# Straight code in place of loops, and a second layer that reads x1 in the on-chip buffer

### What does this kernel compute?

```python
x = x + _L0_xattn_ref(_layernorm(x), ctx, ctx, ...)   # l2-normed q and k, softmax, layer norm on the result
x = x + _L0_ffn_ref(_layernorm(x), weight)            # Hadamard, 4-bit levels per row, ternary weight
x = x + _L1_xattn_ref(_layernorm(x), ctx, ...)        # clipped scores, softmax
x = x + _L1_ffn_ref(_layernorm(x), W1, b1, W2, b2)    # ternary W1, gelu, ternary W2
```

### What was edited?

All loops are written out: `steps` emits all 19 steps and `steps_b` all 8 groups one after the other, and so does the store at the end, with constants for all semaphore values and addresses. In layer 1 the statistics and the normalise read tq, as soon as the sums are there, and write to xn[1] as before. The fetch of x1 into xn[1] is gone; x1 is still stored, and the fetch into X[1] now waits for that store itself. Before the rounding overwrites tq it waits, beside the store of x1, for the normalise that reads tq. An assertion keeps the normalise of layer 1 ahead of the rounding in the list; the list itself is the same.

```diff
-def steps(eng, emit, chain=None):
-    base = [[0] * 8] * 2
-    def alone(active, i):
-        uses, counts = plan(active, base, None)
-        emit(active, i, i % 2, uses)
-        return plus(base, counts)
-    for i in range(3):
-        base = alone(ALL[:i + 1], i)
...
-    with eng.Fori(0, (B - 4) // 2) as r:
...
-        for odd in range(2):
-            uses = plan(ALL, plus(base, both, odd), [[since[n] for n in x] for x in both])[0]
-            emit(ALL, 2 * r + (4 + odd), odd, uses)
...
+def steps(emit):
     base = [[0] * 8] * 2
+    for i in range(B + len(ALL) - 1):
+        active = [part for n, part in enumerate(ALL) if 0 <= i - n < B]
+        uses, counts = plan(active, base)
         emit(active, i, i % 2, uses)
+        base = plus(base, counts)
...
-            with eng.Fori(1, pairs - 1) as r:
...
-                for slot in range(2):
-                    step_b(2 * r + slot, slot, r, True)
...
+        def steps_b(step_b):
+            for n in range(B // GB):
+                step_b(n, n % 2, n // 2, n + 1 < B // GB)
...
@@ all_read
-            last = {u.bank: u.read_at for u in uses}
-            if len(last) > 1:
-                last = {n: value if isinstance(value, int) else eng.lower_val(value) for n, value in last.items()}
-            for n, value in last.items():
+            for n, value in {u.bank: u.read_at for u in uses}.items():
                 eng.wait_ge(read[n], value)
...
@@ SyncE: fetch, load_front
+                    sp.wait_ge(x1_stored.sem, x1_stored.at(b))
                     sp.dma_start(X[1], batch(x1d, b)).then_inc(res_loaded[1].sem, 16)
...
                     sp.dma_start(tiles(cT_raw[1]), batch(ctxd, b)).then_inc(ctx_fetched.sem, 16)
-                    sp.wait_ge(x1_stored.sem, x1_stored.at(b))
-                    sp.dma_start(xn[1], batch(x1d, b)).then_inc(x_loaded[1].sem, 16)
...
@@ ScalarE: normalise, round
-                            normalised(f"A{l}", xn[l][:, k, :], xn[l][:, k, :], k, xn_ready[l].sem)
+                            normalised(f"A{l}", xn[l][:, k, :], (xn[0], tq)[l][:, k, :], k, xn_ready[l].sem)
...
                             act.wait_ge(x1_stored.sem, x1_stored.at(b - 1))
+                            act.wait_ge(xn_ready[1].sem, xn_ready[1].at(b - 1))
...
@@ VectorE: stats
-                        dve.wait_ge(x_loaded[l].sem, x_loaded[l].at(b))
+                        source, ready = ((xn[0], x_loaded), (tq, x1_ready))[l]
+                        dve.wait_ge(ready.sem, ready.at(b))
                         for k in range(NT):
-                            ln_stats(f"A{l}", xn[l][:, k, :], k, stats_A[l].sem)
+                            ln_stats(f"A{l}", source[:, k, :], k, stats_A[l].sem)
```

More of the change, by code:

```diff
@@ L67, in __init__ @@
     def __init__(self, eng, sem):
-        self.eng, self.sem, self.n, self.offset = eng, sem, 0, 0
+        self.eng, self.sem, self.n = eng, sem, 0
     def __call__(self, ins):
@@ L72, in __call__ @@
         self.n += 1
-        self.eng.wait_ge(self.sem, self.offset + self.n)
+        self.eng.wait_ge(self.sem, self.n)
 ORDER = ("0021312111112210000002010100001110011011100131330003333101033333031133113113102113331133312322102323"
@@ L234, in kept_apart @@
     places = [[TASKS.index(task) for task in x] for x in APART]
-    return all(b < c or d < a for a, b, c, d in places)
+    return all(b < c or d < a for a, b, c, d in places) and \
+        TASKS.index(("normalise", 1)) < TASKS.index(("round", 0, 0))
 assert kept_apart()
@@ L253, in __init__, with plan @@
         self.bank, self.filled_at, self.free_at, self.read_at = bank, filled_at, free_at, read_at
-def plan(active, base, offset):
+def plan(active, base):
     count = [[0] * 8, [0] * 8]
@@ L266, in plan, with plus @@
         filled, read = (base[k][n] + count[k][n] for k in range(2))
[L267 to L270, removed]
+        uses[name] = Use(n, filled, read - 1, read)
     return uses, count
-def plus(base, counts, times=1):
-    return [[a + times * n for a, n in zip(x, y)] for x, y in zip(base, counts)]
-def steps(eng, emit, chain=None):
+def plus(base, counts):
+    return [[a + n for a, n in zip(x, y)] for x, y in zip(base, counts)]
+def steps(emit):
     base = [[0] * 8] * 2
-    def alone(active, i):
-        uses, counts = plan(active, base, None)
+    for i in range(B + len(ALL) - 1):
+        active = [part for n, part in enumerate(ALL) if 0 <= i - n < B]
+        uses, counts = plan(active, base)
         emit(active, i, i % 2, uses)
-        return plus(base, counts)
-    for i in range(3):
-        base = alone(ALL[:i + 1], i)
[L290 to L293, removed]
-    with eng.Fori(0, (B - 4) // 2) as r:
-        if chain:
-            chain.offset = r * (2 * per)
-        since = {n: r * (2 * n) for n in sorted({n for x in both for n in x})}
-        for odd in range(2):
-            uses = plan(ALL, plus(base, both, odd), [[since[n] for n in x] for x in both])[0]
-            emit(ALL, 2 * r + (4 + odd), odd, uses)
[L301 to L306, removed]
+        base = plus(base, counts)
 def xattn_ffn(nc, t):
@@ L441, in batch @@
         def batch(d, b):
-            return d[b] if isinstance(b, int) else d[bass.ds(b, 1)].rearrange("a p t d -> p (a t) d")
+            return d[b]
         filled = [sem(f"bank{n}_filled") for n in range(8)]
@@ L462, in signals @@
             return [Signal(sem(f"{name}_{l}"), k) for l, k in enumerate(per_batch)]
-        x_loaded = signals("x_loaded", 16, 16)
+        x_loaded = Signal(sem("x_loaded"), 16)
         ctx_loaded = Signal(sem("ctx_loaded"), 16)
@@ L515, in later @@
         def later(eng, s, value):
-            if not isinstance(value, int) or value > 0:
+            if value > 0:
                 eng.wait_ge(s, value)
@@ L522, in g_lo_wait @@
             later(eng, g_lo[f % 2], s * (FC // 2) + f // 2 + 1)
-        def steps_b(step_b, eng, chain=None):
-            pairs = B // GB // 2
-            per = 0
-            for slot in range(2):
-                n = chain.n if chain else 0
-                step_b(slot, slot, 0, True)
-                per += chain.n - n if chain else 0
-            with eng.Fori(1, pairs - 1) as r:
-                if chain:
-                    chain.offset = (r - 1) * per
-                for slot in range(2):
-                    step_b(2 * r + slot, slot, r, True)
[L537 to L541, removed]
+        def steps_b(step_b):
+            for n in range(B // GB):
+                step_b(n, n % 2, n // 2, n + 1 < B // GB)
         def cols(a, s, k):
@@ L586, in beside @@
         def beside(i, task, *plans):
-            return [plan[task] if isinstance(i, int) and i == step and task in plan else None for step, plan in plans]
+            return [plan[task] if i == step and task in plan else None for step, plan in plans]
         split_at = (0, {("stats", 0): 0, ("normalise", 0): 1, ("split_ctx", 0, NT - 1): 2, ("split_x", 0, NT - 1): 3})
@@ L626, in load @@
                     sp.dma_start(Xb[slot][:, g * NT:(g + 1) * NT, :], batch(x2d, s * GB + g)).then_inc(xb_loaded[slot], 16)
-            sp.dma_start(xn0, batch(xd, 0)).then_inc(x_loaded[0].sem, 16)
+            sp.dma_start(xn0, batch(xd, 0)).then_inc(x_loaded.sem, 16)
             load_w(0)
@@ L642, in fetch @@
             def fetch(l, b):
-                later_batch = not (isinstance(b, int) and b == 0)
+                later_batch = b > 0
                 if l == 0:
@@ L653, in fetch @@
                         sp.wait_ge(x2_stored.sem, x2_stored.at(b - 1))
+                    sp.wait_ge(x1_stored.sem, x1_stored.at(b))
                     sp.dma_start(X[1], batch(x1d, b)).then_inc(res_loaded[1].sem, 16)
             def load_front(l, b, active, use):
-                later_batch = not (isinstance(b, int) and b == 0)
+                later_batch = b > 0
                 if l == 0 and later_batch:
                     sp.wait_ge(qk_hi[0].sem, qk_hi[0].at(b - 1))
-                    sp.dma_start(xn[0], batch(xd, b)).then_inc(x_loaded[0].sem, 16)
+                    sp.dma_start(xn[0], batch(xd, b)).then_inc(x_loaded.sem, 16)
                     sp.dma_start(CT, batch(cd, b)).then_inc(ctx_loaded.sem, 16)
@@ L667, in load_front @@
                     sp.dma_start(tiles(cT_raw[1]), batch(ctxd, b)).then_inc(ctx_fetched.sem, 16)
-                    sp.wait_ge(x1_stored.sem, x1_stored.at(b))
-                    sp.dma_start(xn[1], batch(x1d, b)).then_inc(x_loaded[1].sem, 16)
             def step(active, i, odd, use):
-                if isinstance(i, int) and i == B:
+                if i == B:
                     sp.wait_ge(p_hi[0].sem, p_hi[0].at(B - 2))
@@ L691, in step @@
                     elif kind == "fetch":
-                        if isinstance(i, int) and i == 1:
+                        if i == 1:
                             sp.wait_ge(bias_lo, len(bias_names))
@@ L695, in step @@
                         fetch(l, b)
-                        if isinstance(i, int) and i == B and l == 0:
```

(48 more changed lines are left out.)

### What did one profiled run look like?

The page is one execution under the profiler, slowest core; times in us unless marked ns, Lnnn a source line. Parts: engine busy times, 40 slices in busy tenths (PEclk is TensorE's granted clock), DMA queues, the critical chain, the costliest instruction groups (busy, mean ns, idle before and its releaser), DMA issues. The chain is left out here.

```text
span 1970.5 us, 49738 instructions
## 1 busy us (share of the span) xinstructions
PE 1760.1 (89%) x18714; PEld 1068.9 (54%) x18714; DVE 1242.5 (63%) x2454; ACT 1051.9 (53%) x1954; POOL 909.3 (46%) x1038
## 2 busy tenths in 40 slices
PE   4578899999999999999999999677748999999998
PEld 2345566665665665666666566454444444444443
DVE  4445687785876877778578687685593444444432
ACT  4546658667685685875868658453352222222221
POOL 1335548456484573854747548362252222122221
PEclk9689999999999999999999999878768999999999
DMA  4211211302112022021120211332130100111100
GB/s 171 100 38 42 90 39 64 101 2 102 51 52 102 7 96 79 25 100 40 65 99 3 102 39 64 138 107 94 49 130 32 43 22 22 43 43 43 43 22 22
DMA packets 48656, 124.36 MB, mean 63 GB/s; under 512 B 5644, under 2 KB 9868, under 8 KB 47384
## 3 DMA queue, kind: packets, MB, share of 16 engines
q1 hardware_dynamic: 46104, 112.64, 16.6%
q0 software_dynamic: 2304, 8.39, 1.1%
HBM read 81.17 MB, written 31.46 MB: 57 GB/s over the span
## 5 line engine op out<-in xcount | busy, mean ns | idle before, releaser
L795 POOL TENSOR_TENSOR arena<-arena 128x512 f16<-128x512 f32 x512 | 560.2, 1117 | 229.4 <-ACT arena L951 229.1
L943 ACT ACTIVATE arena<-psum 128x512 f32<-128x512 f32 x512 | 311.9, 616 | 129.7 <-PE psum L1463 72.1
L951 ACT ACTIVATE arena<-arena 128x512 f16<-128x512 f32 x512 | 331.0, 655 | 0.8 <-PE psum L1498 0.8
L993 ACT ACTIVATE arena<-psum,arena 128x512 f32<-128x512 f32 x128 | 88.1, 688 | 360.7 <-PE psum L1515 360.7
L1331 PE MATMUL psum<-arena 128*128 128x512 f16 x672 | 262.3, 390 | 10.5 <-DVE arena L1076 5.6
L1332 PE MATMUL psum<-arena 128*128 128x512 f16 x672 | 259.8, 387 | 0.0
L1335 PE MATMUL psum<-arena 128*128 128x512 f16 x672 | 259.0, 385 | 0.0
L1525 PE MATMUL psum<-arena 128*128 128x512 f16 x1024 | 242.1, 378 | 8.1 <-DVE arena L1268 7.5
L1515 PE MATMUL psum<-arena 128*128 128x512 f16 x1024 | 243.3, 380 | 1.4 <-DVE arena L1256 1.4
L825 POOL TENSOR_TENSOR arena<-arena 128x512 f16<-128x512 f32 x64 | 73.0, 1140 | 360.0 <-DVE arena L1263 360.0
L1263 DVE CAST arena<-arena 128x512 f16<-128x512 f32 x128 | 72.4, 566 | 251.4 <-ACT arena L993 251.3
(11 more groups left out here) (120 smaller groups left out, 3355.4 us busy)
## 6 DMA issues: line engine op xcount, KB each, us to landing
arena<-x_scratch SPq DMA_DIRECT2D x48, 512.0 KB, 4.3
arena<-in_x SPq DMA_DIRECT2D x32, 512.0 KB, 5.0
arena<-in_L_ffn_W SPq DMA_DIRECT2D x16, 1024.0 KB, 5.3
arena<-arena SPq DMA_DIRECT2D x16, 512.0 KB, 6.7
x_scratch<-arena POOLq DMA_DIRECT2D x16, 512.0 KB, 3.1
x_scratch<-arena SPq DMA_DIRECT2D x16, 512.0 KB, 3.0
out<-arena SPq DMA_DIRECT2D x16, 512.0 KB, 3.6
arena<-in_ctx SPq DMA_DIRECT2D x16, 384.0 KB, 4.8
```

The source lines that it names most:

```text
L795: gp.tensor_tensor(pl[l][:, h % NP, :], pf[l][:, h % NF, :], ph[l][:, h % NP, :], ALU.subtract).then_inc(p_lo[l].sem, 1)
L943: sc.activation(pf[l][:, h % NF, :], bank(u.bank), ACT.Exp, scale=SCALE / (QS * QS) if l == 0 else SCALE).then_inc(read[u.bank], 1)
L951: sc.activation(ph[l][:, h % NP, :], pf[l][:, h % NF, :], ACT.Copy).then_inc(p_hi[l].sem, 1)
```

### How fast was the old version?

| | |
|---|---|
| time, median of 3 | 1971.31 us |
| the profiled execution: time, span | 1972.32 us, 1970.5 us |
| TensorE busy | 1760.1 us (89%) |
| VectorE busy | 1242.5 us (63%) |
| ScalarE busy | 1051.9 us (53%) |
| GpSimd busy | 909.3 us (46%) |
| granted TensorE clock, mean | 0.946 |
| instructions counted | 49738 |
| moved by DMA | 124.36 MB, 3.34 MB of it instructions |

### What was predicted before the run?

TensorE was taken to set the pace in the full steps, busy 959.81 of 1000 us. Gains of 25 (pauses), 8 (clock) and 3 us (x1) summed to 36 us, so about 1936 us, range 1914 to 1956.

### Did it help?

Change in run time: -1.5%.

The changed kernel takes 1941.53 us, median of four runs (1939.42 to 1943.18), against 1970.82 us before: a ratio of 0.9851, 95% interval 0.9834 to 0.9868. That is 29.3 us less, inside the forecast range and 5.5 us above the forecast time.

A forecast was written before the change was run, and what follows sets the result against it.

The forecast's parts named there:

- 25 us of pauses: Full steps, 200 to 1200 us, and just behind: straight code removes TensorE's waits without a releaser, 25 us, all on the path.
- 8 us of clock: Full steps: granted clock is 0.97 in hundreds with a pause; about 15 us of full speed, half counted, 8 us.
- 3 us for x1: Last steps, where not all parts run: reading x1 in place removes a store and a fetch before the statistics, 3 us.
- the last 4.4 us: Behind the stretch of full steps: two more TensorE waits without a releaser, 4.4 us, read as the loop's jump back.
- the 15 us of full speed that the clock column lacks: Stretch from 200 to 1200 us: the lowered granted clock taken as about 15 us of full speed; half counted.
- VectorE's 11.0 us of waiting for scratch: Whole execution: VectorE waits for data from scratch only 11.0 us, in six waits, none among the full steps' listed waits.
- The rival, a starving TensorE in the longer program: Longer program: instructions arrive late, TensorE starves a microsecond at each of some fifty places, 1985 us; slower given 0.05.

### Why was the prediction right?

**The main cause is the jump back at the end of a long loop body.** In the kernel before, each of the five jumps back of the loop over the full steps (those in which all four parts of the pipeline work, each on its batch) stopped TensorE for 3.8 to 4.3 us between two matmuls, 20.3 us in all; its branch instruction alone took 3.4 to 3.9 us, and in the first of these pauses the DMA queues moved instructions only. The steps behind a jump took 82.8 to 84.4 us, 27.2 us in all over the 78.0 us of a step in the straight code. The loop's steps that do not follow a jump carry the same register arithmetic and took 78.1 to 78.2 us, so the jump is the cost, and not the arithmetic that goes with a loop. With straight code but x1, the first layer's result, still fetched from memory the kernel took 1946.4 us, and with six loops of one pass, whose branches never jump back, 1946.0 us; before, 1971.4 us.

The forecast gain of 36 us was the sum of 25 us of pauses, 8 us of clock and 3 us for x1. The measured gain is 29.3 us. In the two profiled executions it is made up of 20.3 us of pauses, 6.9 us behind them and 3.7 us in the last steps, less 1.6 us by which the first rounding on ScalarE, early in the pipeline, came later.

**The pauses, said to be 25 us and on the path, measured 20.3 us.** The reading was right, that TensorE's long waits with no releaser before the scores (the first matmuls of a step) are the jumps. The step that was mis-sized is the last 4.4 us: two such waits behind the full steps were counted as the loop's as well, and they stayed, with 4.6 us. Their place gave it away: the longer one, 3.0 us, ends at 1287.7 us, and the loop's last branch falls through at 1257.8 us and takes 0.08 us.

**The clock, put at 8 us, measured about 7 us.** From 300 to 1200 us the granted clock fell to half behind every jump and nowhere else; with the straight code it is 1.00 there. The forecast took half, without a reason, of the 15 us of full speed that the clock column lacks; 27.2 less 20.3 leaves 6.9 us. That it came so near is in part luck: 3 of the 15 us lie between 200 and 300 us, before the first jump, where the clock is 0.97 in the changed kernel too. That the fall follows the standstill, and not the jump, was shown by holding TensorE in the straight code for 5.6 to 5.9 us at the same five places: the clock fell each time, and the steps lost 8.1 us beside the pauses. With and without a jump, a step lost more beside its pause the lower the mean clock was over the next 10 us: 0.8 to 1.0 us where it was 0.83 or more, 1.8 to 2.1 us where it was 0.76 or less. In all ten places that is about half to three quarters of the full speed that the clock lacked over those 10 us. So the loss goes with the clock; a second delay that grows along with it is not excluded.

**Reading x1 in place, without the fetch, was put at 3 us; it gained nothing with the loops kept and 4.9 us beside straight code, and by another way than was argued.** In the profile the last steps are 3.7 us shorter in the changed kernel; that the 3 us came near is luck. VectorE's 11.0 us of waiting for scratch were taken as the statistics' wait for x1. They are all in phase B, the last feed-forward part (behind 1500 us), where the same line reads its input x2: the wait is still there after the change. What the fetch held up was a queue. In step 16, the first without the front of layer 0, SyncE waited for the store of x1 before it fetched it, and the next loads, phase B's weights among them, stood behind. Before, the load of x that follows was issued at 1264.7 us, 0.4 us after the fetch; after, it was issued 5.9 us ahead of the landing of the store. VectorE's rows in that step, before and after:

```profile
1276.79 2.29 DVE L1044 TENSOR_REDUCE arena<-arena 128x1 f32<-128x2048 f32 x1 [14.96 <-DMA arena<-in_L_ffn_W]
1279.00 1.28 DVE L1139 SCALAR_TENSOR_TENSOR arena<-psum,arena 128x512 f16<-128x512 f32 x2
```

```profile
1248.26 2.29 DVE L1001 TENSOR_REDUCE arena<-arena 128x1 f32<-128x2048 f32 x1 [11.83 <-DMA arena<-in_L_ffn_W]
1250.46 1.28 DVE L1097 SCALAR_TENSOR_TENSOR arena<-psum,arena 128x512 f16<-128x512 f32 x2
```

VectorE waits for the weights, 15.0 us before and 11.8 us after; the split behind it in its order frees a bank that TensorE waits for, 13.6 us before and 10.7 us after; in the other kernels it was 13.7 and 14.2 us with the fetch, 10.5 to 11.0 us without. With x1 in place and the loops kept, the last steps were 3.2 us shorter too, but six steps within the loop took 0.2 to 0.3 us more, 1.6 us together, and the total did not move (ratio 1.0002, 0.9993 to 1.0011). Beside straight code the steps lose nothing: 1946.4 us with the fetch, 1941.5 us without. Why the looped steps lose time was not tried. Of these 4.9 us the profiles place about 2 in the last steps; the two executions that were profiled differ by 2.7 us only.

**The rival, a starving TensorE in the longer program, did not occur.** With straight code TensorE has no wait without a releaser from 200 to 1200 us and is busy 973.5 us of it, against 959.8 us before. The Trainium skill, "Advanced Engine Details and Errata", section "ISA Cache", states a cache for instructions of two lines of 256 instructions, and of 128 KB on TensorE. The trace agrees with that for TensorE, and not for all engines. By the Trainium skill's 16 KB for 256 instructions in that section, 128 KB are 2048 instructions, an estimate. A pass of the long loop has 4369 rows in the trace on TensorE, whose next row came after 3.4 to 3.9 us, and a pass of phase B's loop 1159 rows, behind which it came in 0.24 us. But VectorE's 454 and ScalarE's 467 rows in the long loop are fewer than twice 256, and these engines too came back only after 2.4 to 3.0 us. GpSimd's 228 and SyncE's 62 rows came back in 0.3 us. Between these lengths no run shows where the limit lies. The same page of the Trainium skill, section "Control Flow Timing", gives about 108 ns for a compare-and-branch; on TensorE the branches that did not jump took 67 to 96 ns here, the one over phase B's body 240 ns, and those over the long body 3350 to 3853 ns.

### What carries over to other kernels?

A jump back over a long loop body can stop a busy TensorE: here it cost some 4 us of standstill at each pass over a body of 4369 rows, and another third of that behind it while the clock was low, but 0.24 us over a body of 1159 rows. Look for waits with no releaser at the head of the body, price them by comparing a step with a jump to a step without one, and write the loop out if the engine that it stops sets the pace. Before a wait is put down to a transfer, look at which stretch it lies in: a line that serves two stages shows one row. A fetch that nobody waits for may still cost, by what stands behind it in the same queue.

### What was not expected of the hardware?

The same compare-and-branch on TensorE took 3.4 to 3.9 us when it jumped back over the long body, 0.24 us over the body of phase B, and 0.07 to 0.1 us when it fell through. A standstill of TensorE of 3.8 to 4.3 us at a jump cost the step 4.8 to 6.4 us; one of 5.6 to 5.9 us without a jump cost 6.5 to 7.7 us. In a loop of one pass the arithmetic on registers is not in the program that ran, so such a loop does not show what that arithmetic costs.
